# Storing expert rows by indirect transfers during the blocks and reading them back plainly, with keys turned and first folds made ahead

## The edit

The two choices' results get places of their own in `y_rows` by choice and token, with spare rows behind for slots that hold no pair. A `slot` index per block is computed on GpSimd, VectorE and TensorE after the sort. In the expert loop GpSimd issues, after gather j, an indirect store of block j - 8; SyncE no longer stores. After the last store SyncE reads `yg` by eight plain transfers, each of two tiles of one choice. The keys are turned and copied right after the first attention; the first folds stand behind the down products of blocks 20, 21 and 22, in other banks. VectorE normalises tiles 0 to 3 and ScalarE tiles 4 to 7, and the first projection waits for the split of half of the tiles. ScalarE's expert loop is unrolled.

```diff
 F_W = 4 * H + 2 * QD + 2 * S
 R_W = 4 * QD + P
+A_BANKS, V_BANK = (4, 5), 2
+A_BANKS_0, V_BANK_0 = (7, 0), 1
...
         x_rows = nc.dram_tensor("x_rows", (NT * P, XROW // 2), U32).ap()
-        y_rows = nc.dram_tensor("y_rows", (NBLK * P, H), F32).ap()
+        y_rows = nc.dram_tensor("y_rows", ((2 * NT + NBLK) * P, H), F32).ap()
 
         ctx_loaded, cst_loaded, out_stored = sem("ctx_loaded"), sem("cst_loaded"), sem("out_stored")
...
-            link(dve.tensor_copy(R.y_index[:], pos))
             link(dve.tensor_tensor(R.of_block[:, 0], blk[:, :, None].to_broadcast([P, n, R.n_blk]),
...
 
+            dve.wait_ge(bconsts_built, 4)
+            for k in range(2):
+                ins = dve.tensor_tensor(slot_part[:, k], R.of_block[:, 0, k * NT:(k + 1) * NT],
+                                        slot_of[:, k:k + 1, :].to_broadcast([P, NT, NBLK]), ALU.mult)
+            ins.then_inc(slot_parts_ready, 1)
...
             mm.then_inc(owner_summed, 1)
+            pe.wait_ge(slot_parts_ready, 1)
+            for c in range(n):
+                mm = pe.matmul(bank[7][:, 0:R.n_blk], R.at_row[:, c, :], slot_part[:, c // NT, c % NT, :], start=c == 0, stop=c == n - 1)
+            mm.then_inc(slot_summed, 1)
...
             sp.wait_ge(xrow_ready, 1)
             sp.dma_start(x_rows.rearrange("(t p) d -> p t d", p=P), xrow[:].bitcast(U32)).then_inc(xrow_stored, 16)
             for par in range(2):
-                sp.sem_inc(y_stored[par], 16)
-            with sp.Fori(0, NBLK // 2) as i:
-                for par in range(2):
-                    sp.wait_ge(y_copied, 2 * i + par + 2)
-                    sp.dma_start(y_rows[bass.ds((2 * i + par) * P, P), :], y[par][:]).then_inc(y_stored[par], 16)
+                sp.wait_ge(y_stored[par], 16 * (NBLK // 2))
+            y_by_tile = y_rows[0:2 * NT * P].rearrange("(k t p) d -> p k t d", k=2, p=P)
+            for c in range(NT // 2):
+                for k in range(2):
+                    sp.dma_start(yg[:, 2 * c:2 * c + 2, k, :], y_by_tile[:, k, 2 * c:2 * c + 2]).then_inc(y_back[c], 16)
 
             sp.wait_ge(x2_ready, NT)
...
+            link(pool.tensor_scalar(spare[:], cst[:, C_IOTA:C_IOTA + NBLK], float(P), float(2 * NT * P), ALU.mult, ALU.add))
+            link(pool.tensor_scalar(slot_of[:, 0, :], spare[:], -1.0, None, ALU.mult))
+            pool.tensor_scalar(slot_of[:, 1, :], spare[:], -1.0, float(NT * P), ALU.mult, ALU.add).then_inc(bconsts_built, 1)
             pool.wait_ge(xrow_stored, 16)
             pool.wait_ge(owner_ready, 1)
-            for j in range(NBLK):
-                if j >= 4:
+            for j in range(NBLK + 8):
+                if 4 <= j < NBLK:
                     pool.wait_ge(xgT_ready, j - 2)
                     pool.wait_ge(gathered[j % 4], 16 * (j // 4))
-                pool.indirect_dma_start(out=xg[j % 4][:].bitcast(U32), out_offset=None, in_=x_rows,
-                                        in_offset=bass.IndirectOffsetOnAxis(ap=RB.owner[:, j:j + 1], axis=0)).then_inc(gathered[j % 4], 16)
-            for par in range(2):
-                pool.wait_ge(y_stored[par], 16 * (NBLK // 2) + 16)
-            for t in range(NT):
-                for k in range(2):
-                    c = k * NT + t
-                    pool.indirect_dma_start(out=yg[:, t, k, :], out_offset=None, in_=y_rows,
-                                            in_offset=bass.IndirectOffsetOnAxis(ap=RB.y_index[:, c:c + 1], axis=0)).then_inc(y_back[t], 16)
+                if j < NBLK:
+                    pool.indirect_dma_start(out=xg[j % 4][:].bitcast(U32), out_offset=None, in_=x_rows,
+                                            in_offset=bass.IndirectOffsetOnAxis(ap=RB.owner[:, j:j + 1], axis=0)).then_inc(gathered[j % 4], 16)
+                if j == 8:
+                    pool.wait_ge(slot_ready, 1)
+                if j >= 8:
+                    b = j - 8
+                    pool.wait_ge(y_copied, b + 2)
+                    pool.indirect_dma_start(out=y_rows, out_offset=bass.IndirectOffsetOnAxis(ap=slot[:, b:b + 1], axis=0),
+                                            in_=y[b % 2][:], in_offset=None).then_inc(y_stored[b % 2], 16)
 
...
 
+            pe.wait_ge(kv_rotated, 1)
+            for t in range(NT):
+                mm = pe.transpose(bank[t // 4][:, (t % 4) * P:(t % 4 + 1) * P], kvr[:, t].rearrange("p a d -> p (a d)"), identf[:])
+            mm.then_inc(kv_turned, 1)
...
 
+            def fold_queries(u, q, par, banks):
+
+                pe.wait_ge(f_loaded[par], 32 * q + 32)
+                for c in range(2):
+                    if banks == A_BANKS:
+                        pe.wait_ge(s_less, 2 * u + 1 + c)
+                    for h in range(2):
+                        mm = pe.matmul(bank[banks[c]][:, h * QD:(h + 1) * QD], f_wq[par][:, h, c * P:(c + 1) * P],
+                                       f_kcq[par][:, h, :], start=True, stop=True)
+                    mm.then_inc(A_ready, 1)
+
...
+                mm.then_inc(M_ready, 1)
+
+            def fold(u, q, par):
+                fold_queries(u, q, par, A_BANKS)
+                pe.wait_ge(qrT_ready, 2 * u + 2)
+                fold_values(u, par, V_BANK)
...
                 if j + 3 < NBLK:
                     gate_up(j + 3, (j + 1) % 2, expert_of(j + 3))
                 down(j, j % 2, e_down)
+                if j == NBLK - 4:
+                    fold_queries(0, 0, 0, A_BANKS_0)
+                if j == NBLK - 3:
+                    pe.wait_ge(hid_done, NBLK + 1)
+                    fold_values(0, 0, V_BANK_0)
+                if j == NBLK - 2:
+                    fold_keys(0, 0)
 
 
...
             pe.wait_ge(y_copied, NBLK + 1)
-            for t in range(NT):
...
                 def project(n):
                     c, g = UNITS[n]
                     pe.wait_ge(roped_ready, NUNIT * u + n + 1)
+                    if isinstance(u, int) and u == 0 and n == 1:
+                        pe.wait_ge(XNT_split, NT // 2)
 
                     terms = ((AW_hi[par], XNT_hi), (AW_hi[par], XNT_lo), (AW_lo[par], XNT_hi))
...
             pe.wait_ge(V_done, 1)
             pe.wait_ge(M_done, 1)
-            pe.wait_ge(XN_ready, 2)
+            pe.wait_ge(kvrT_ready, 2)
             for h in range(NT // 2):
+                if h == 0:
+                    pe.wait_ge(XN_ready, 2)
+                if h == NT // 4:
+                    pe.wait_ge(XN_acted, NT // 2)
                 for k in range(2):
                     for t in range(2):
                         mm = pe.transpose(bank[h][:, (2 * k + t) * P:(2 * k + t + 1) * P],
...
                 mm.then_inc(XN_turned, 1)
-            pe.wait_ge(XNT_split, NT // 2)
+            pe.wait_ge(XNT_split, NT // 4)
             rotated(0, 0)
...
 
+            act.wait_ge(kv_turned, 1)
+            for h in range(2):
+                act.activation(kvrT[:, h * 512:(h + 1) * 512], bank[h][:], ACT.Copy).then_inc(kvrT_ready, 1)
 
...
                 act.wait_ge(y_ready, j + 1)
-                act.wait_ge(y_stored[par], 16 * h + 16)
+                if h:
+                    act.wait_ge(y_stored[par], 16 * h)
                 act.activation(y[par][:], bank[6][:, 0:H], ACT.Copy, scale=hs[r][:, 5:6]).then_inc(y_copied, 1)
...
                     hidden_scaled(0, 0)
-            with act.Fori(0, NBLK // 4 - 1) as i:
+            for i in range(NBLK // 4 - 1):
                 for r in range(4):
...
 
-            act.wait_ge(kv_turned, 1)
-            for h in range(2):
-                act.activation(kvrT[:, h * 512:(h + 1) * 512], bank[4 + h][:], ACT.Copy).then_inc(kvrT_ready, 1)
             act.sem_inc(qrT_ready, 2)
...
 
-            def fold(u, par):
+            def fold(u, par, banks=A_BANKS, at=V_BANK):
                 for c in range(2):
                     act.wait_ge(A_ready, 2 * u + c + 1)
-                    act.activation(AW_hi[par][:, c, :], bank[4 + c][:, 0:2 * QD], ACT.Copy).then_inc(A_done, 1)
+                    act.activation(AW_hi[par][:, c, :], bank[banks[c]][:, 0:2 * QD], ACT.Copy).then_inc(A_done, 1)
                 act.wait_ge(V_ready, u + 1)
-                act.activation(VW[:, bass.ds(u, 1), :].rearrange("p a o -> p (a o)"), bank[2][:, 0:H], ACT.Copy).then_inc(V_done, 1)
+                act.activation(VW[:, bass.ds(u, 1), :].rearrange("p a o -> p (a o)"), bank[at][:, 0:H], ACT.Copy).then_inc(V_done, 1)
 
...
 
-            fold(0, 0)
+            fold(0, 0, A_BANKS_0, V_BANK_0)
+            act.wait_ge(scales_q_ready, 1)
+            for t in range(NT // 2, NT):
+                act.activation(XN[:, t, :], X[:, t, :], ACT.Identity, scale=rstd[:, t:t + 1], bias=less_mean_q[:, t:t + 1]).then_inc(XN_acted, 1)
             for h in range(NT // 2):
...
 
+            dve.wait_ge(slot_summed, 1)
+            dve.tensor_scalar(slot_f[:, 0, :], bank[7][:, 0:NBLK], 0.0, cst[:, C_ROW:C_ROW + 1], ALU.is_ge, ALU.mult)
+            link(dve.tensor_tensor(slot_f[:, 1, :], spare[:], bank[7][:, 0:NBLK], ALU.add))
```

(56 more changed lines are left out.)

## What the kernel has to compute

```python
# first layer's experts, choices TOP_K = 2 of E = 8
combine = jnp.sum(top_w[..., None] * jax.nn.one_hot(top_i, E, dtype=x.dtype), axis=1)
out = jnp.zeros_like(x)
for e in range(E):
    y_e = expert_ffn(x, gate_w[e], up_w[e], down_w[e])     # three quantised products
    out = out + combine[:, e:e + 1] * y_e
...
x = x + out
# second layer's attention, on the normalised rows
q_hk = (hidden_q @ Wq.T).reshape(Bv, Sv, H, K)
q_big = jnp.einsum('bshk,hkq->bshq', q_hk, w_kc_q)
kv_r = _apply_rope(kv_c, sin_k[None], cos_k[None])
```

## Baseline

| what | value |
|---|---|
| time, median of 3 runs | 587.16 us (585.28 to 587.3) |
| the profiled execution's own time | 583.16 us |
| its span | 581.1 us |
| busy: PE, DVE, ACT, POOL | 71%, 65%, 40%, 19% |
| expert loop, start of `hid` L1404 to the next | 204.11 to 207.42 us |
| last block's output copied (`y` L1075) | 229.08 us, 0.48 us long |
| granted clock, 220 to 229.6 / 229.6 to 262 / 262 to 266 / 266 to 290 us | 0.76 / 0.50 / 0.50 / 1.00 |

### One profiled run, no edit

One profiled execution on the slowest core, in us unless ns is written; L12 is line 12 of the kernel. 1 busy time (PEld: TensorE's weight loads), 2 busy tenths in 40 slices (PEclk: granted clock), 3 DMA queues, 4 the chain that ended last, 5 costly groups with the idle time before them and its releaser, 6 DMA issues.

```text
span 581.1 us, 11152 instructions
## 1 busy us (share of the span) xinstructions
PE 409.8 (71%) x3604; PEld 286.7 (49%) x3611; DVE 380.2 (65%) x946; ACT 231.5 (40%) x479; POOL 112.5 (19%) x115
## 2 busy tenths in 40 slices
PE   2647677433565555408999999999999998156992
PEld 1435455321233333306657667576574887134771
DVE  5999999855989994575485665856657436711452
ACT  3758888231778884101112313223132313312440
POOL 1070000004222300730000000850000490600014
PEclk9978888765889997558999999999999999555997
DMA  8935630511122211342124033010000700340001
GB/s 301 399 144 210 257 111 2 141 37 28 36 57 68 54 44 41 90 143 66 45 81 126 3 122 91 33 70 0 0 0 23 288 1 1 145 145 1 0 9 63
DMA packets 19504, 50.51 MB, mean 87 GB/s; under 512 B 2344, under 2 KB 9648, under 8 KB 18448
## 3 DMA queue, kind: packets, MB, share of 16 engines
q1 hardware_dynamic: 16912, 43.25, 21.7%
q0 software_dynamic: 2560, 6.84, 4.4%
HBM read 43.25 MB, written 6.82 MB: 86 GB/s over the span
## 4 chain that ended last, share of the span: by engine, by line
PE 48%; DVE 31%; issue 8%; ACT 4%; POOL 4%; DMA 3%; DVEq 1%; ACTq 0%; SPq 0%; POOLq 0%
PE bank L790 12%; PE bank L958 6%; PE bank L799 5%; PE bank L885 5%; PE bank L805 4%; DVE mx L1244 3%; DVE hid L1405 3%; DVE hs L1407 3%; DVE hid L1404 3%; PE bank L846 3%; POOL yg L520 3%; DVE raw L1283 2%; PE bank L774 2%; PE bank L762 2%; PE bank L826 2%
## 5 line engine op out<-in xcount | busy, mean ns | idle before, releaser
L1450 DVE TENSOR_TENSOR roped<-bank,cst 128x512 f32<-128x512 f32 x96 | 61.9, 686 | 46.5 <-PE bank L790 45.0
L533 POOL TENSOR_TENSOR WE<-WE,wT 128x512 f32<-128x512 f32 x32 | 40.4, 1299 | 185.6 <-DMA WE<-_L_ffn_expert_masks_dram 112.7
L513 POOL DMA_INDIRECT xg<-x_rows,owner_b x24 | 23.2, 966 | 139.3 <-DVE owner_b L365 94.5
L790 PE MATMUL bank<-XNT_hi,AW_hi 128*128 128x512 f32 x96 | 41.3, 430 | 1.7 <-DVE XNT_lo L1479 1.4
L1117 ACT ACTIVATE prob<-prob 128x512 f32<-128x512 f32 x16 | 10.0, 632 | 76.3 <-DVE prob L1459 76.3
L790 PE MATMUL bank<-XNT_hi,AW_lo 128*128 128x512 f32 x96 | 37.9, 395 | 0.0
L790 PE MATMUL bank<-XNT_lo,AW_hi 128*128 128x512 f32 x96 | 37.8, 393 | 0.0
L715 PE MATMUL bank<-ident,hid_q 128*128 128x128 bf16 x96 | 9.9, 229 | 32.8 <-DVE hid_q L1416 30.5
L799 PE MATMUL bank<-roped,MW 128*64 128x512 f32 x128 | 31.0, 604 | 0.1
L885 PE MATMUL bank<-VW,ctxT 128*128 128x256 f32 x128 | 30.0, 385 | 0.0
L790 PEld LDWEIGHTS bank<-XNT_hi,AW_hi 128*128 128x128 f32 x96 | 18.0, 187 | 22.4 <-DVE roped L1450 17.4
(11 more groups left out here) (289 smaller groups left out, 982.6 us busy)
## 6 DMA issues: line engine op xcount, KB each, us to landing
raw<-in_L_ffn_w_dram SPq DMA_DIRECT2D x8, 1536.0 KB, 6.8
f_all<-in_L_xattn_fold_dram SPq DMA_DIRECT2D x8, 768.0 KB, 5.1
kv<-in_keys_values_dram SPq DMA_DIRECT2D x8, 656.0 KB, 7.8
WE<-_L_ffn_expert_masks_dram SPq DMA_DIRECT2D x5, 768.0 KB, 7.9
y_rows<-y SPq DMA_DIRECT2D x24, 128.0 KB, 2.1
WE<-_L_ffn_expert_masks_dram SPq DMA_DIRECT2D x3, 1024.0 KB, 8.7
f_rot<-in_L_xattn_rot_dram SPq DMA_DIRECT2D x8, 224.0 KB, 7.0
WE<-_L_ffn_expert_masks_dram SPq DMA_DIRECT2D x1, 1280.0 KB, 13.5
```

Of the source, the lines that this page charges most:

```text
L513: pool.indirect_dma_start(out=xg[j % 4][:].bitcast(U32), out_offset=None, in_=x_rows, in_offset=bass.IndirectOffsetOnAxis(ap=RB.owner[:, j ...
L533: pool.tensor_tensor(WE[:, e], WE[:, e], wT[:], ALU.mult).then_inc(WE_ready, 1)
L790: mm = pe.matmul(bank[g][:], a[:, k, c * P:(c + 1) * P], b[:, k, g * 512:(g + 1) * 512], start=k == 0 and i == 0, stop=k == 1 and i == 2)
L1450: ins = dve.tensor_tensor(roped[n][:, r, :].rearrange("p (b s) -> p b s", s=S), src, cst[:, None, at:at + S].to_broadcast([P, 8, S]), ALU. ...
```

## Expected

A serial handover after the last store, with sixteen GpSimd gathers in a row, was taken to hold the kernel. An earlier first projection (-10 us) and a longer tail (+2 us) gave -8 us: 579.5 us, range 575 to 585.

## Timing with the edit

Change in run time: -1.6%.

| kernel | median of its runs | range |
|---|---|---|
| before | 586.22 us (4 runs) | 584.85 to 587.3 |
| changed | 576.78 us (4 runs) | 575.26 to 578.26 |

The ratio is 0.984, with a 95% interval of 0.9802 to 0.9878: 9.4 us less. The profiled execution of the changed kernel took 577.35 us with a span of 575.2 us.

A forecast was written before the change was run, and what follows sets the result against it.

The forecast's parts named there:

- the sixteen gathers left the path: After the last block: sixteen serial GpSimd gathers, 16 x 1.25 = 20 us against VectorE's 12 us, leave the path.
- What replaces them: After the last block: one indirect store (0.95 us issue, some 2.8 us landing), plain read (first pair 3.5 us), VectorE's sums.
- The sums of eight tiles: VectorE after the read: 8 x 1.5 = 12 us, with the other reads arriving ahead of VectorE.
- The work made ahead: First folds between the last blocks' matmuls cost 2 us; other work made ahead lay beside the gathers and gives nothing.
- Normalising on two engines, first projection behind half of the split: Before the first projection: half the scaling goes to ScalarE, 1.3 us instead of 2.7; projection starts at 257 instead of 267.3.
- The low clock: At the first projection: it may begin at the lower clock, which may cost 1 us of the gain.
- The way to a slower kernel: Inside the expert loop: 24 more GpSimd issues and stores add 0.5 us per block, 12 us, time 591 us; slower 0.05.

## Afterwards

### Why the prediction was right, and where steps of it failed

The prediction was 579.5 us with a range of 575 to 585; the changed kernel took 576.78 us. The forecast gain was 8 us, the measured one 9.4. (8 us off the 587.16 us then known give 579.2; the 579.5 was rounded up from there.)

**Main cause: the sixteen gathers left the path. Right.** GpSimd issued them one after another, 0.95 us each (three of them 1.20) and 0.30 us between two, from 232.22 us until the last landed at 254.7. With the gathers and plain stores put back into the changed kernel and all else kept, it took 583.5 us, 6.7 us more, and its first projection started at 265.59 us instead of 258.40. The other way round, with the indirect stores and the plain read alone on top of the kernel before (and the slot arithmetic and the unrolled loop, which stayed with them), it took 580.76 us against 586.34.

**What replaces them. Right in kind, with one term counted twice.** The prediction had 7.3 us from the last output to the first sum: 0.95 us to issue the store, 2.8 us for it to land, and 3.5 us of read. But the 2.83 us of the last gather, from which the 2.8 was taken, run from the start of its issue at 251.86 us to its landing, so they hold the 0.95 us already. Measured were 6.2 us, from 231.43 to 237.65: 0.27 us before the issue, 2.38 us from the issue's start to the landing, 0.08 us to the read's first issue, and 3.5 us of read. The 3.5 us had been put down without a row to take it from, and that it came out is luck. The sums of eight tiles took 12.7 us against 12 forecast, with 0.7 us of it a wait for the second pair, which the prediction had not expected. So 1.1 us too much on one side met 0.7 us too little on the other.

The Trainium skill, "DMA: Bandwidth & Descriptors", section "Anatomy of one DMA — SWDGE (gpsimd) path", gives 2.0 us plus the bytes over 436 KB per us for one such transfer, which makes an estimate of 2.3 us for 128 KB. This trace's 2.38 us for the last store agrees, and so does the median of 2.4 us over all 24 stores; the sixteen gathers of the kernel before, of the same size, had a longer median, 2.8 us.

**The work made ahead. Wrong.** The changed kernel turns the keys and makes the first folds (products of weights alone, for the second layer's attention) during and before the blocks instead of behind the last one. The prediction said that this work "lay beside the gathers and gives nothing", and counted only its cost, 2 us of a longer tail. The cost was there: from the start of the last block's `hid` (VectorE's product, 220.82 us before and 221.26 us after) to the copy of the last output, 8.3 us became 9.7 with TensorE's folds in between, so 1.4 us, and the copy started 1.9 us later than before. With the folds back behind the last block those two points lay 8.3 us apart again. But with them there the kernel was 2.2 us slower, 578.96 us. (The lowest of its runs, 578.09 us, lies just within the changed kernel's 575.26 to 578.26, but the traces give the same size: 1.4 us gained in the tail, 4.4 us lost before the first sum, 0.7 us gained in the sums, which then have no wait in them.)

VectorE's part of the folds, `MW`, stands ahead of its sums in its program order, and waits for TensorE's fold of the keys at the low clock; in the kernel before it ran at 239.57 us and the first sum at 240.18. Beside the gathers this wait cost nothing by the trace, as VectorE caught up and then waited for the last gather, which landed at 254.7 us. Once the gathers were gone it became what the sums wait for: with the folds behind the last block they started at 241.41 us, although their read had begun at 233.50. Made ahead, `MW` was done by 233.5 us and the sums started with their data at 237.65. The sum of the prediction came out near the time all the same, because it let VectorE start with the data and so held this gain already, without a name. That is luck: the same sum with the folds left behind the last block, and their 2 us struck out, gives 577 us (587.16 - 10), where 578.96 was measured.

**Normalising on two engines, first projection behind half of the split. Right.** The normalised rows are turned (transposed) on TensorE and split into a high and a low part before the projections read them. The forecast start of the turn was 255.5 us with the longer tail (253.5 + 2), measured 255.05; the forecast start of the projection 259 us, measured 258.40. With all tiles on VectorE and the whole split awaited the kernel took 579.01 us, 2.2 us more. The trace of that run puts 1.1 us of the delay before the turn and 1.5 us behind it; the two parts were not timed one by one.

**The low clock. Seen, at half the size.** The prediction gave it up to 1 us and left it out of its sum. The granted clock was 0.54 on average from 255 to 260 us, so nearly all of this stretch ran at the lower level (0.50, 1.2 GHz), and 1.00 (2.4 GHz) after 260. The first 24 matmuls of the projection took 6.71 us against 6.19. TensorE had been idle for some 24 us before the turn at 255.05 us. How much of the low level the projection meets differs from trace to trace: the first 24 matmuls took 6.19 us in the kernel before, 6.18 with all tiles normalised on VectorE, 6.58 with the gathers back, 7.25 with the folds back and 7.48 with the stores alone. In the kernel before and with the stores alone the projection started equally far behind the start of the turn (5.05 and 5.06 us), yet in one at a granted clock of 1.00 and in the other at 0.50, so the earlier start of the projection is not the whole of it.

**The way to a slower kernel. It did not happen.** Each block was to grow by 0.5 us through GpSimd's stores. From the first `hid` to the last the loop took 77.5 us in both kernels (143.3 to 220.8, and 143.8 to 221.3). The slot arithmetic (the index that tells each row of a block its place in `y_rows`), which the sum left out, cost 0.5 us at the loop's start by the chain of waits: ScalarE's first `hs` at 139.40 us followed VectorE's block weights (138.96, 0.36 us long), where before it started at 138.90 behind TensorE. No kernel without it was timed.

**The rest, 1.4 us of 9.4.** The first projection started 8.9 us earlier in the profiled executions and gave 0.5 us back at the low clock, so 8.4 us; the forecast had 8 in all. The runs' own spread of some 3 us is larger than what is left.

### What to carry to other kernels

A permutation has to be done once, on the way out or on the way in. Done on the way out, by transfers that overlap the blocks which make the rows, only the last one is exposed, and the read back can be plain: here 16 x 1.25 us of serial issue became one store of 2.4 us and a read that kept ahead of its reader but for 0.7 us. Before such a wait is taken away, look for the second wait that has been hiding under it: in each engine's program order, list what stands ahead of the first use of the data, and when it ended. Here that was a product of weights, which could move ahead at 1.4 us of tail and paid some 2.2 us net once the stores had uncovered it. And look at where a duration starts before adding it to another: in these traces a transfer's time from issue to landing already holds the issue.

### What the runs showed of the hardware

GpSimd could issue 24 gathers and 24 stores inside a loop that VectorE holds at 3.3 us per block without stretching it: 77.5 us from the first block's `hid` to the last with the stores and without. A store's issue took 1.01 us on average there against 0.95 us for most of the gathers that the kernel before issued behind the loop:

```profile
L542 POOL DMA_INDIRECT y_rows<-y,slot x24 | 24.3, 1012 | 27.0 <-ACT y L1119 22.7
```

Unexpected was the granted clock near the loop's end. From 218 to 222 us it was 1.00 in the kernel before and 0.58 in the changed one, though TensorE's busy time in the 8 us ahead was the same (3.94 us and 3.88 us). The up and gate products of the last block took 1.88 us there instead of 1.04, and its `hid` came 3.66 us after the one before it instead of 3.31. The views by stretch (us, then each engine's busy time, and the granted clock before the last two numbers), first the kernel before and then the changed one:

```profile
210.00:218.00 8.00, 3.94 (x31) 2.44 (x32) 7.20 (x20) 6.50 (x14) 0.00 (x0) 1.00 0.13 44
218.00:222.00 4.00, 1.92 (x13) 1.00 (x12) 3.67 (x10) 2.92 (x6) 0.00 (x0) 1.00 0.09 31
```

```profile
210.00:218.00 8.00, 3.88 (x31) 2.44 (x32) 7.19 (x21) 6.55 (x15) 2.92 (x3) 1.00 0.08 33
218.00:222.00 4.00, 3.50 (x14) 2.15 (x12) 3.41 (x10) 1.96 (x5) 0.05 (x1) 0.58 0.08 33
```

All four variants show it too (0.57 to 0.69), also the one with no indirect stores (0.58) and the ones with the folds behind the loop (0.69 and 0.61). So neither the stores nor the folds are needed for it. What the five have in common, the slot arithmetic and ScalarE's unrolled loop, was not taken out, and only one execution of each kernel was traced, so a difference between executions is not ruled out; the cause stays open. It is a small term: about 0.8 us on those products, and 0.35 us at the last `hid`.

The granted clock also goes with the spread of a kernel's runs. Of the 12 runs of the kernel before in the session of the experiments, the fastest, 583.21 us, had a mean granted clock of 0.861 and the slowest, 587.57 us, one of 0.829. The profiled execution of before, at 583.16 us, had 0.861 too.
